# Routing and experts of a transformer layer in one program block, with shared buffers and a last stage that sums in place

**Trace summary.** How to read it: one execution, slowest core, us unless ns; L and a number is a source line. 1 busy time by engine, 2 the same in 40 slices (tenths; PEclk the granted TensorE clock), 3 DMA queues, 4 the chain that set the end, 5 groups by cost and what they waited for, 6 DMA issues and landing times. The chain is left out here.

```text
span 1960.7 us, 41448 instructions
## 1 busy us (share of the span) xinstructions
PE 1726.6 (88%) x15392; PEld 738.8 (38%) x15393; DVE 1576.9 (80%) x2306; ACT 1404.0 (72%) x2685; POOL 365.9 (19%) x591
## 2 busy tenths in 40 slices
PE   7799999999999999999999999998566539999991
PEld 4342222222222222222222222222455438888880
DVE  6589999999999999999999999992888634444446
ACT  4558999999999999999999999996212114444440
POOL 7650100101101010010110101000033332222220
PEclk9899999999999999999999999999877659999995
DMA  7662231221422112122112221101744122222217
GB/s 216 190 182 64 54 52 35 45 52 38 130 45 46 45 39 51 35 45 50 40 45 44 46 45 38 31 13 56 275 159 159 55 77 65 64 63 63 65 55 260
DMA packets 106595, 153.48 MB, mean 78 GB/s; under 512 B 23344, under 2 KB 72629, under 8 KB 106425
## 3 DMA queue, kind: packets, MB, share of 16 engines
q1 hardware_dynamic: 95672, 130.12, 25.2%
q0 software_dynamic: 6528, 16.89, 2.5%
q10 hardware_dynamic: 4224, 4.19, 0.6%
HBM read 90.32 MB, written 61.08 MB: 77 GB/s over the span
## 5 line engine op out<-in xcount | busy, mean ns | idle before, releaser
L591 DVE TENSOR_REDUCE a_negmax<-a_mps 128x1 f32<-128x1024 f32 x1024 | 1174.2, 1216 | 87.5 <-PE a_mps L449 86.8
L739 ACT ACTIVATE a_p<-a_ring 128x512 f32<-128x512 f32 x2048 | 1105.3, 598 | 58.4 <-PE a_ring L471 43.4
L484 PE MATMUL a_ring<-a_p,a_v 128*32 128x256 f32 x8192 | 654.4, 391 | 18.9 <-ACT a_oT L704 18.9
L471 PE MATMUL a_ring<-a_q,a_k 51*128 51x512 bf16 x2048 | 636.1, 383 | 11.3 <-DMA a_q<-a_mparts 6.3
L449 PE MATMUL a_mps<-a_k,a_q 48*128 48x512 bf16 x2048 | 628.6, 383 | 12.4 <-DMA a_v<-v_quads 9.6
L484 PEld LDWEIGHTS a_ring<-a_p,a_v 128*32 128x32 f32 x8192 | 163.4, 108 | 426.4 <-issue 246.2
L471 PEld LDWEIGHTS a_ring<-a_q,a_k 51*128 51x128 bf16 x2048 | 127.4, 93 | 466.1 <-ACT a_p L739 397.9
L383 POOL TENSOR_TENSOR a_mparts<-a_mrow,a_unit 16x128 bf16<-16x128 f32 x64 | 28.6, 446 | 1061.8 <-ACT a_mrow L696 1061.8
L1354 DVE TENSOR_SCALAR e_relu<-e_hps 128x512 f32<-128x512 f32 x73 | 50.5, 691 | 143.6 <-PE e_hps L1286 143.6
L1286 PE MATMUL e_hps<-e_xT,e_w 128*128 128x128 f32 x1168 | 148.7, 281 | 14.4 <-issue 13.1
L1286 PEld LDWEIGHTS e_hps<-e_xT,e_w 128*128 128x128 f32 x1168 | 137.6, 193 | 37.1 <-issue 33.1
(11 more groups left out here) (191 smaller groups left out, 1219.4 us busy)
## 6 DMA issues: line engine op xcount, KB each, us to landing
o_quads<-a_oT SPq DMA_DIRECT2D x32, 512.0 KB, 2.7
a_k<-k_parts SPq DMA_DIRECT2D x384, 32.0 KB
a_q<-q_parts SPq DMA_DIRECT2D x384, 32.0 KB
m_o<-o_quads SPq DMA_DIRECT2D x6, 2048.0 KB, 11.2
e_x<-x_rows SPq DMA_DIRECT2D x76, 129.5 KB, 2.1
v_quads<-p_vaug SPq DMA_DIRECT2D x8, 1024.0 KB, 5.8
a_v<-v_quads SPq DMA_DIRECT2D x32, 256.0 KB
c_yk<-y_pairs SPq DMA_DIRECT2D x8, 1024.0 KB, 7.8
```

Of the source, the lines that this page charges most:

```text
L471: pe.matmul(eps[e % 3][:], ks[q % NBUF][rows, f // 2, u % ST * P:(u % ST + 1) * P], qs[q % NBUF][rows, u // ST, f // 2, :], start=True, st ...
L484: last = pe.matmul(ops[32 * f:32 * f + VW, cols], vs[q % NBUF][:, i, (f // 2) * VW:(f // 2 + 1) * VW], probs[u % NPROB][:, f, cols], start ...
L591: dve.tensor_reduce(negmax[m % NMAX][:, col:col + 1], mps[i % 2][:], AX.X, ALU.max, negate=True).then_inc(mtaken[i % 2], 1)
L739: act.activation(probs[w % NPROB][:, f, :], eps[e % 3][:], ACT.Exp).then_inc(edone, 1)
```

**Old kernel.**

- median of three runs: 1963.13 us (1959.75 to 1965.91)
- the profiled execution: 1962.49 us, span 1960.7 us
- granted clock of TensorE, mean: 0.943
- PE / PEld: 1726.6 us (88%) / 738.8 us (38%)
- DVE: 1576.9 us (80%)
- ACT: 1404.0 us (72%)
- POOL: 365.9 us (19%)
- chain that ended last, by line: L1286 7%, L1295 6%, load of the pairs 1%

**Task.**

```python
# L0_attn_query: (4, 1024, 256) f32; 16 heads; 8 experts of 256 x 512 and 512 x 256
def _L0_ffn_ref(x, router_w, w1, w2):
    logits = jnp.einsum('btd,ed->bte', x, router_w)
    top_vals, top_idx = jax.lax.top_k(logits, K)            # K = 2
    top_w = jax.nn.softmax(top_vals, axis=-1)
    xf = x.reshape(N, Dd)
    h = jnp.einsum('nd,edh->enh', xf, w1)
    h = jnp.square(jax.nn.relu(h))
    y = jnp.einsum('enh,ehd->end', h, w2)
    y_sel = y[idx_f, jnp.arange(N)[:, None]]
    out = jnp.einsum('nk,nkd->nd', w_f, y_sel)
    return out.reshape(Bb, Tt, Dd)
x = L0_attn_query
mod = (_silu(L0_c) @ L0_wmod).reshape(L0_c.shape[0], 6, 1, -1)
...
h = _layernorm(x, axis=-1) * (1 + ca) + sa
x = x + ga * _L0_attn_ref(h, ...)
h = _layernorm(x, axis=-1) * (1 + cb) + sb
x = x + gb * _L0_ffn_ref(h, L0_ffn_router_w, L0_ffn_w1, L0_ffn_w2)
return x
```

**Change tried.**

`route` and `experts` become one function, `back`, with one program block: each engine runs its part of the routing and goes straight on to its part of the experts. What the block's end did is now done by waits: TensorE and ScalarE wait for the tables, SyncE for the scatters. The experts' buffers, in SBUF and PSUM, are views of those of the routing. The semaphores that start at one are all raised at the start of the merged block. In the last stage the buffers `z` are gone, and all three operations write to `og`, so the wait for its store stands ahead of the first.

```diff
-        route(nc, sb, pb, sem, locals())
-        experts(nc, sb, pb, sem, locals())
+        back(nc, sb, pb, sem, locals())
...
-def route(nc, sb, pb, sem, g):
+def back(nc, sb, pb, sem, g):
...
-        xs = two("m_x", [P, TT, E])
+
+        pieces = {n: sb(c, f"m_{n}", [P, 2, TT, E]) for n in ("x", "tmp", "an")}
+        xs, tmp, an = ([pieces[n][:, r] for r in range(2)] for n in ("x", "tmp", "an"))
...
-            ge, gc = sb(c, "m_ge", [P, NTAB, NEXP]), sb(c, "m_gc", [P, NTAB, NEXP])
+            ge, gc = (an[r].rearrange("p t e -> p (t e)")[:, 0:NTAB * NEXP].rearrange("p (j n) -> p j n", n=NEXP) for r in range(2))
...
+        then = experts(nc, c, sb, sem, g, locals())
         block = c.enter_context(nc.Block())
...
+        @block.sync
+        def _(sp):
+            route_sync(sp)
+            then["sync"](sp)
 
         @block.gpsimd
         def _(pool):
-            for s_ in (*x_turned, *xT_ready, *hid_ps, *relu_done, *hT_ready, *y_ps, *y_ready, *weighed):
+            for s_ in then["free"]:
                 pool.sem_inc(s_, FREE)
...
+            route_gpsimd(pool)
+            then["gpsimd"](pool)
...
+def experts(nc, c, sb, sem, g, r_):
...
+    halves = [[t[:].rearrange("p q t -> p (q t)")[:, h * 1024:(h + 1) * 1024] for h in range(2)] for t in r_["os_"]]
+    w1t = [v.rearrange("p (c h) -> p c h", c=CE) for v in halves[0]]
+    rl, hT = ([v[:, q * HID:(q + 1) * HID].rearrange("p (c t) -> p c t", c=CH) for q in range(2)] for v in halves[1])
+    ys = [g["wT"][n][:, i] for n in ("wv", "wo") for i in range(CE)]
...
+    gates = [g["wT"][n][:, i] for n in ("wq", "wk") for i in range(CE)]
+    yk = [r_["pieces"][n][:].rearrange("p r t e -> p (r t e)").rearrange("p (t k e) -> p t k e", t=TT, k=2) for n in ("x", "tmp", "an")]
+    og = [v[:].rearrange("p c t -> p (c t)").rearrange("p (t e) -> p t e", t=TT) for v in r_["aT"]]
+    og.append(r_["h2"][0][:].rearrange("p t e -> p (t e)")[:, 0:TT * E].rearrange("p (t e) -> p t e", t=TT))
+    xps, hps, yps = ([t[:, q * 512:(q + 1) * 512] for q in range(2)] for t in (*r_["big"], r_["gen"][0]))
...
+    def sync(sp):
...
+        for r in range(2):
+            sp.wait_ge(r_["sent"][r], r_["SENT"] * B)
+        for s in range(NX):
+            load(s, s, 0)
...
+    def tensor(pe):
...
+        pe.wait_ge(g["w_loaded"], 32 * NEXP)
+        pe.wait_ge(r_["S"]["tables_ready"], 1)
+        turn_x(0, 0)
+        hidden(0, 0)
...
+    def scalar(act):
...
+        act.wait_ge(g["w_loaded"], 32 * NEXP)
+        act.wait_ge(r_["S"]["tables_ready"], 1)
+        weights(0, 0, expert(0))
+        weights(1, 0, expert(1))
...
-                st.done(dve.tensor_tensor(z[n % 2][:], yk[r][:, :, 0, :], yk[r][:, :, 1, :], ALU.add))
-                st.done(dve.tensor_tensor(z[n % 2][:], z[n % 2][:], gates[:, n // 2:n // 2 + 1, :].broadcast_to((P, TT, E)), ALU.mult))
-                if n >= NY:
-                    dve.wait_ge(stored[r], 16 * (n // NY))
-                dve.tensor_tensor(og[r][:], z[n % 2][:], g["x1s"][:, n], ALU.add).then_inc(summed, 1)
...
+            dve.wait_ge(pair_in[r], 16 * (n // NY + 1))
+            if n >= NY:
+                dve.wait_ge(stored[r], 16 * (n // NY))
+            st.done(dve.tensor_tensor(og[r], yk[r][:, :, 0, :], yk[r][:, :, 1, :], ALU.add))
+            st.done(dve.tensor_tensor(og[r], og[r], gates[n // 2].rearrange("p (o e) -> p o e", o=1).broadcast_to((P, TT, E)), ALU.mult))
+            dve.tensor_tensor(og[r], og[r], g["x1s"][:, n], ALU.add).then_inc(summed, 1)
```

More of the change, by code:

```diff
@@ L759, in route @@
         D = two("m_D", [P, TT * HEADS, 16])
-        tmp = two("m_tmp", [P, TT, E])
         ss = two("m_ss", [P, TT * HEADS])
@@ L765, in route @@
         nt = sb(c, "m_newton", [P, TT * HEADS])
-        an = two("m_an", [P, TT, E])
         aT = two("m_aT", [P, CE, BLK])
@@ L806, in route @@
         sent = [sem(c, f"m_sent{i}") for i in range(2)]
-        block = c.enter_context(nc.Block())
         FREE = 1
@@ L814, in route, with route_sync @@
         flat = lambda v: v[:].rearrange("p t e -> p (t e)")
-        @block.sync
-        def _(sp):
+        def route_sync(sp):
             def load_o(b, r):
@@ L863, in _, with route_gpsimd @@
             sp.wait_ge(S["z_stored"], 16 * (NEXP + 1))
-        @block.gpsimd
-        def _(pool):
+        def route_gpsimd(pool):
             for s_ in (*turn_taken, S["h2_free"], S["rank_taken"], S["rank_ps"], S["wo_ps"]):
@@ L901, in _, with route_tensor @@
                 pool.sem_inc(S["h2_free"], 1)
-        @block.tensor
-        def _(pe):
+        def route_tensor(pe):
             def turn(src, dst, out_sem):
@@ L981, in _, with route_scalar @@
             pe.matmul(big[0][:, 0:NEXP], ones[:], seen[0][:], start=True, stop=True).then_inc(S["count_ps"], 1)
-        @block.scalar
-        def _(act):
+        def route_scalar(act):
             for it in range(B):
@@ L1002, in _, with route_vector @@
                     act.activation(hT[r][:].rearrange("p c t -> p (c t)"), gen[r][:], ACT.Copy).then_inc(S["hT_ready"], 1)
-        @block.vector
-        def _(dve):
+        def route_vector(dve):
             wide = (P, TT, E)
@@ L1227, in _ @@
+        then = experts(nc, c, sb, sem, g, locals())
+        block = c.enter_context(nc.Block())
+        @block.sync
+        def _(sp):
+            route_sync(sp)
+            then["sync"](sp)
         @block.gpsimd
         def _(pool):
-            for s_ in (*x_turned, *xT_ready, *hid_ps, *relu_done, *hT_ready, *y_ps, *y_ready, *weighed):
+            for s_ in then["free"]:
                 pool.sem_inc(s_, FREE)
[L1231 to L1258, removed]
-                if n >= NY:
-                    sp.wait_ge(summed, n - NY + 1)
-                sp.dma_start(yk[n % NY][:].rearrange("p t k e -> p t (k e)"), pairs[n]).then_inc(pair_in[n % NY], 16)
+            route_gpsimd(pool)
@@ L1263, in _ @@
+            then["gpsimd"](pool)
         @block.tensor
         def _(pe):
[L1265 to L1307, removed]
+            route_tensor(pe)
+            then["tensor"](pe)
         @block.scalar
         def _(act):
[L1311 to L1316, removed]
@@ L1318, in weights @@
-            def weights(s, rounds, e):
-                q, n = s % 2, (NX // 2) * rounds + s // 2
-                act.wait_ge(hid_ps[q], n + FREE)
-                act.activation(w1t[q][:].rearrange("p c h -> p (c h)"), g["w1s"][:, bass.ds(e, 1)].rearrange("p a c h -> p (a c h)"), ACT.Copy).then_inc(w1_ready[q], 1)
-            def expert(j):
-                at = g["expert_of"][0:1, j:j + 1] if isinstance(j, int) else g["expert_of"][0:1, bass.ds(j, 1)]
-                return act.value_load(at, min_val=0, max_val=NEXP - 1)
@@ L1328, in _ @@
-            act.wait_ge(g["w_loaded"], 32 * NEXP)
-            weights(0, 0, expert(0))
-            weights(1, 0, expert(1))
-            keep_x(0, 0)
-            keep_x(1, 0)
-            with act.Fori(0, ROUNDS) as it:
-                es = [expert(NX * it + (s + 2)) for s in range(NX)]
-                for s in range(NX):
-                    q, n = s % 2, (NX // 2) * it + s // 2
-                    act.wait_ge(relu_done[q], n + 1 + FREE)
-                    act.wait_ge(y_ps[q], n + FREE)
-                    act.activation(hT[q][:].rearrange("p c t -> p (c t)"), rl[q][:].rearrange("p c t -> p (c t)"), ACT.Square).then_inc(hT_ready[q], 1)
-                    keep_x((s + 2) % NX, it + (s + 2) // NX)
-                    weights((s + 2) % NX, it + (s + 2) // NX, es[s])
@@ L1342, in _ @@
-            for n in range(2 * B):
-                act.wait_ge(summed, n + 1)
-                act.dma_start(ov[n], og[n % NY][:]).then_inc(stored[n % NY], 16)
-            for r in range(NY):
-                act.wait_ge(stored[r], 16 * len(range(r, 2 * B, NY)))
+            route_scalar(act)
+            then["scalar"](act)
         @block.vector
         def _(dve):
-            def relu(s, rounds):
-                q, n = s % 2, (NX // 2) * rounds + s // 2
-                dve.wait_ge(hid_ps[q], n + 1 + FREE)
-                dve.wait_ge(hT_ready[q], n + FREE)
-                dve.tensor_scalar(rl[q][:].rearrange("p c t -> p (c t)"), hps[q][:], 0.0, None, ALU.max).then_inc(relu_done[q], 1)
@@ L1356, in _ @@
-            st = Steps(dve, v_step)
-            def weigh(s, rounds):
-                q, n, j = s % 2, count_of(s, rounds), NX * rounds + s
-                dve.wait_ge(ratio_ready[q], n + 1)
-                st.done(dve.tensor_tensor(first[s][:], xt[s][:, E + 1:E + 2], g["expert_f"][:, j:j + 1], ALU.is_equal))
-                if rounds:
-                    dve.wait_ge(y_stored[s], 16 * rounds)
-                st.done(dve.scalar_tensor_tensor(dest[s][:], first[s][:], -1.0, xt[s][:, E:E + 1], ALU.mult, ALU.add))
-                st.done(dve.tensor_scalar(rec[:], ratio[s][:], 1.0, None, ALU.add))
-                st.done(dve.reciprocal(rec[:], rec[:]))
```

(194 more changed lines are left out.)

**Outcome.** New time over old: 0.9983, so close to no change.

| | before | after |
|---|---|---|
| median, 19 runs each | 1963.13 us | 1959.84 us |
| lowest to highest | 1959.75 to 1967.52 | 1957.22 to 1963.59 |
| ratio, after to before | | 0.9983, 95% interval 0.9976 to 0.9990 |
| the profiled execution, its span | 1962.49, 1960.7 us | 1958.19, 1956.4 us |
| PE, DVE, ACT busy | 1726.6, 1576.9, 1404.0 us | 1730.1, 1576.5, 1404.5 us |

The kernel became 3.3 us faster (1963.13 x 0.0017; the interval allows 2.0 to 4.7). The engines' busy times differ by at most 3.5 us, and none became shorter by more than 0.4 us, so what was gained is waiting. Lines of the new file are numbered otherwise, and the experts' tiles bear the routing's names (m_big, m_gen, m_o, wv_T).

What follows compares the result with a forecast made beforehand. The prediction had the routing end on GpSimd with indirect DMAs and the experts then run on TensorE. From 1963.1 us, - 5.2 + 1.5 + 1.0 gave 1960.4 us, range 1955.5 to 1964.5.

Steps and rivals of the forecast that it cites:

- the seam between the two blocks: Between routing and experts: the first expert tile's load waits only for the scatters, which takes 5.2 us off.
- The 16 raises ahead of the routing: Start of the routing: GpSimd raises 16 more semaphores before the triangle TensorE waits for, which adds 1.5 us.
- The last stage: Last stage: in-place sums make block 3's first addition wait for block 0's store, later blocks similarly; adds 1.0 us.
- The strongest way to the other side: Last stage: stores land a microsecond or more late, five waits add 1 to 2 us each; kernel takes 1966 us.
- the earlier copies of the expert weights: Start of the experts: the weights' copies move ahead, but TensorE waits for the tile, so they bring nothing.

**Why the prediction was right, and which of its steps was off.**

The change puts routing and experts of a transformer layer into one program block, lets the experts use the routing's buffers, and sums in place in the last stage. Measured: 1963.13 us before, 1959.84 us after, ratio 0.9983 (0.9976 to 0.9990). The forecast was 1960.4 us, a gain of 0.14%; 0.17% came of it.

- **The main cause is the seam between the two blocks.** The forecast took 5.2 us off it. From the issue of the last scatter to the first expert tile's load it took 8.23 us before and 2.81 us after, a gain of 5.42 us. With the block cut in two again, the 16 raises at the start of its second part and all else left changed, that stretch was 8.50 us and the kernel took 1964.97 us, ratio to before 1.0004 (0.9994 to 1.0014): the whole gain gone. The kernel before shows no DMA traffic from 1608 us on and no load until 1613.43 us; what stood between was only the end of one block and the start of the next. How that time divides between the two, no run shows. Most of the 2.81 us that remain are the last scatter's own landing, since the load needs the rows in HBM: it landed 2.6 us after its issue. "DMA: Bandwidth & Descriptors" of the Trainium skill, in its account of the two cost components, puts a fixed cost of about 2 us on a DMA, most of it the receipt of the write. The size agrees, the division does not: this scatter's traffic ran from 1607.3 to 1607.8 us, so 1.4 us of the 2.6 lay ahead of it, in which GpSimd was busy with the instruction for 0.96 us, and only some 0.7 us behind it.

- **The 16 raises ahead of the routing give part of it back.** The forecast put 1.5 us on them, from at most 0.8 us for six. They cost 1.25 us, 0.078 us each; by that price the six make 0.47 of the 0.79 us, and the rest was there without them. TensorE's first transpose waits for a triangle that GpSimd makes behind them. With the raises moved behind the triangle TensorE started 1.26 us sooner against SyncE's first DMA, and the kernel took 1958.47 us (ratio 0.9971, 0.9961 to 0.9981, which overlaps the changed kernel's). With 32 more of them GpSimd started 2.49 us later, and the kernel took 1963.54 us (1.0003, 0.9993 to 1.0013). The step was right, its size 0.25 us too large.

- **The last stage was the term that was mis-sized.** The forecast put 1.0 us on the wait for the store, which the in-place sums move ahead of the first operation. Four of the five blocks behind the third did wait, 0.15 to 0.6 us each and 1.2 us in all, but the stage grew by 0.51 us only, from 30.51 to 31.02 us. The step that was off took these waits as coming on top, and set nothing against them. Before the change VectorE waited for loads at three of these places (0.8 us in all); with the first two operations back in a buffer of their own the waits for stores were gone, 1.0 us of waits for loads stood in their place, and the stage took 30.91 us. Four traces with the sums in place have 30.72 to 31.07 us for the stage, two without have 30.51 and 30.91, so even the 0.51 us is not shown to be their cost. The later blocks go at the pace of the transfers: behind the fifth block's first addition the blocks came 4.0 us apart before and 4.1 us after, against 3.7 us in the first four, while the DMA engines moved 399 and 401 GB/s (before, 1937 to 1941 and 1941 to 1945 us). So a wait for a store mostly stands in for a wait for a load. The strongest way to the other side, in which stores land a microsecond or more too late, every block waits 1 to 2 us and the kernel takes 1966 us, did not come: the longest wait for a store was 0.56 us.

- **That the earlier copies of the expert weights bring nothing held.** They ran at 1598 us instead of 1614 us, and TensorE's first transpose still waited for the tile, 2.22 us behind the load's issue (2.41 us before).

- **The sum.** Forecast: -5.2 + 1.5 + 1.0 = -2.7 us. By the traces, without the routing's own length: -5.42 + 1.25 + 0.51 + 0.06 - 0.25 + 0.14 = -3.7 us. By the medians: -3.3 us, with a gain of 2.0 to 4.7 us in the interval. The forecast's seam was 0.2 us too small, its raises 0.25 and its last stage 0.5 us too large. All three errors make the gain too small, and the sum is 1.0 us short of the traces'; that the forecast lies within 0.6 us of the measured median is closer than the terms are, and the interval is too wide to judge it. The two profiled executions differ by 4.3 us in the span, because two more stretches moved, the first of which the change doesn't touch: the attention ended 1.31 us later, and the routing, from its first transpose to its last scatter, was 1.89 us shorter.

- **The shorter routing is not shown to be a gain of the change.** It looks like one in the two traces, and there the granted clock explains part of it. From TensorE's first transpose to its first group of matmuls with Wo it took 28.9 us in all six traces. That group took 6.54 us before, with the clock at half (1.2 GHz) until 1401.9 us, and 5.56 us after, with full clock (2.4 GHz) from 1402.5 us: it had started 2.56 us later and ran 3.8 instead of 5.8 us at half clock. The lines are the group and two stretches of one microsecond (last columns: clock, DMA share, GB/s), first before, then after.

```profile
1396.15 6.54 PE L929 MATMUL m_gen<-m_wog,m_aT 128*128 128x256 f32 x16 [1.21 <-ACT m_aT L994]
...
1401.00:1402.00 1.00, 1.00 (x4) 0.82 (x3) 0.00 (x0) 0.00 (x0) 0.00 (x0) 0.54 1.10 348
1402.00:1403.00 1.00, 1.00 (x9) 0.88 (x8) 0.22 (x1) 0.00 (x0) 0.00 (x0) 1.00 1.10 348
```

```profile
1398.71 5.56 PE L923 MATMUL m_gen<-m_wog,m_aT 128*128 128x256 f32 x16 [1.21 <-ACT m_aT L987]
...
1402.00:1403.00 1.00, 1.00 (x5) 0.86 (x4) 0.00 (x0) 0.00 (x0) 0.00 (x0) 0.75 1.11 351
1403.00:1404.00 1.00, 1.00 (x6) 0.87 (x6) 0.00 (x0) 0.00 (x0) 0.00 (x0) 1.00 1.09 347
```

The kernels that had this group short (5.2 to 5.8 us: the changed one, with the raises behind the triangle, with the first two sums back in a buffer of their own) routed in 236.0 to 236.5 us; those that had it long (6.4 to 6.5 us: before, the block cut in two, 32 more raises) in 237.7 to 237.9 us. Full clock came 3.1 to 4.3 us behind the group's start in the first three and 5.5 to 5.8 us behind it in the others. Of the latter one has the merged block and two have the shared buffers, so neither alone makes the routing short. And the medians speak against it: with the 1.89 us counted in, the stretches behind the attention give a gain of 5.6 us, more than the 4.7 us that the interval allows. "TensorE: Matmul & The Clock Gate" of the Trainium skill says in its first part that the clock rises with activity rather than being the default; the traces agree, with half clock granted through the idle seam (0.50 at 1608 us) and full clock later. Whether the point at which the clock rises depends in a lasting way on when the routing starts is open: there is one trace of each kernel.

**What to carry to other kernels.**

Where two blocks follow each other and the second could start on data alone, look between them in the timeline for a stretch with no engine busy and no DMA traffic: here it was over 5 us, and one merged block with waits of its own on three engines took it away. What the merge moves to the front must not stand ahead of the first operation that another engine waits for; here 16 raises there cost a quarter of the gain, and a few lines lower they no longer stood ahead of TensorE's start. In a stage that goes at the pace of its DMAs, count a new wait only by what it adds to the stage, not by its length.

**What the runs showed of the hardware that was not expected.**

Raising a semaphore by an instruction of its own cost GpSimd 0.078 us each (16 took 1.25 us, 32 took 2.49 us), somewhat more than VectorE took for a memset of one column (0.059 us). A later start of the routing is not reliably given back by TensorE's clock. With 48 raises ahead of the routing GpSimd started 3.75 us later than with all 16 behind the triangle, and the routing was 1.33 us longer, not shorter (237.80 and 236.47 us, one trace each). Between the kernels before and after it went the other way: 1.25 us later and 1.89 us shorter. The untouched attention alone ended between 1361.0 and 1367.4 us in the six profiled executions, more than any effect of this change; the small effects were read from stretches within a trace.
